# Staging of the first group's y, a third room of raw weights, and the place of the down weights' sums in a layer of attention and feed-forward

## The edit

The first group's y is staged in the same way as the second's: one piece of the first or second group is turned in each of the units 4 to 25 (before: the second group's in the units 13 to 17 and 20 to 25, the first's directly in 18 to 27 and at the end), and reloads come in eighths, the first group's in the units 18 to 25. Raw weights have three rooms: group 0's go into the room that the weights' sums take later, groups 1 and 2 into the old two; group 1 is loaded in unit 30. The down weights' chunks go with groups 2 to 7. The tiles of the down weights wd22, wd11 and wds21 have other places, and their loads come at other points of the last two steps.

```diff
-RELOADS = 4
-STAGE_UNITS = (13, 14, 15, 16, 17, 20, 21, 22, 23, 24, 25)
+RELOADS = 8
+STAGE_UNIT = 4
...
-    wrow1 = [at(f"wrow1{i}", o * KB, ...) for i, o in enumerate((186, 154))]
-    wrow2 = [at(f"wrow2{i}", o * KB, ...) for i, o in enumerate((170, 174))]
-    wrow3 = [at(f"wrow3{i}", o * KB, ...) for i, o in enumerate((178, 166))]
+    wrow1 = [at(f"wrow1{i}", o * KB, ...) for i, o in enumerate((186, 154, 190))]
+    wrow2 = [at(f"wrow2{i}", o * KB, ...) for i, o in enumerate((170, 174, 194))]
+    wrow3 = [at(f"wrow3{i}", o * KB, ...) for i, o in enumerate((178, 166, 198))]
...
-    wd22 = wd_comp("wd22", (170, 178, 186))
-    wd11 = wd_comp("wd11", (154, 174, 190))
-    wds21 = wd_comp("wds21", (194, 166, 30))
+    wd22 = wd_comp("wd22", (154, 174, 166))
+    wd11 = wd_comp("wd11", (170, 178, 190))
+    wds21 = wd_comp("wds21", (194, 186, 30))
...
+    def w_room(k):
+        return (k + 1) % 2 if k else 2
...
             if u == NU - 4:
                 e.wait_ge(pe_k, K_MM * NU)
                 load_w(0)
                 load_w3(0)
+            if u == NU - 2:
+                load_w(1)
+                load_w3(1)
...
-        load_w(1)
-        load_w3(1)
-        for k in range(1, KW):
+        load_w(2)
+        load_w3(2)
+        for k in range(2, KW):
...
-            n = 2 * (k - 3)
-            wst_too = 3 <= k <= 8
+            n = 2 * (k - 2)
+            wst_too = 2 <= k <= 7
             if k == 2:
                 e.wait_ge(dve_y, Y_DONE[1] - 2)
-                e.wait_ge(yz_out, 16 * PIECES[1])
-            if k == 3:
+                e.wait_ge(pe_gu, pe_done(0, "x31", 1))
+                e.wait_ge(yz_out, 16 * (PIECES[0] + PIECES[1]))
+            if k == 2:
...
-            if LEAD <= u < GSTEPS:
-                y_piece(0, u - LEAD)
-            if u == GSTEPS - 2:
-                y_piece(0, PIECES[0] - 1)
-            if u - 1 in STAGE_UNITS:
-                keep_piece(1, STAGE_UNITS.index(u - 1))
-            if u in STAGE_UNITS:
-                turn_piece(1, STAGE_UNITS.index(u))
+            if 0 < u - STAGE_UNIT <= PIECES[0] + PIECES[1]:
+                keep_piece(*divmod(u - STAGE_UNIT - 1, PIECES[0]))
+            if 0 <= u - STAGE_UNIT < PIECES[0] + PIECES[1]:
+                turn_piece(*divmod(u - STAGE_UNIT, PIECES[0]))
+            if LEAD <= u < LEAD + RELOADS:
+                reload(0, u - LEAD)
...
-            if it == L:
-                e.wait_ge(pe_gu, pe_done(L - 1, "x23", 1))
-                e.wait_ge(pool_w, W_OPS * (summed(KW) - 1))
-                load_wd(9)
-                load_wd(10)
-                load_wd(11)
...
-            if it == L:
-                e.wait_ge(pool_w, W_OPS * summed(KW))
-                e.wait_ge(pe_gu, pe_done(L, "d1a", 1))
-                load_wd(12)
-                load_wd(13)
...
             if it == L:
                 e.wait_ge(pe_gu, pe_done(L, "r13", 1))
+                e.wait_ge(pool_w, W_OPS * summed(KW))
+                load_wd(12)
+                load_wd(13)
+                load_wd(15)
                 load_y(0)
                 load_y(1)
-                load_wd(15)
                 load_wd(16)
...
             store_h(it, o[4])
+            if it == L - 1:
+                e.wait_ge(pool_w, W_OPS * (summed(KW) - 1))
+                e.wait_ge(pe_gu, pe_done(it, "d3a", 1))
+                load_wd(9)
+                load_wd(10)
+                load_wd(11)
```

More of the change, by code:

```diff
@@ L179, in build_program @@
     wdx_dram = nc.dram_tensor("wdx", [12, P, 7, 512], BF16, kind="Internal")
-    yt_dram = nc.dram_tensor("ytd", [2, P, ND, 1536], BF16, kind="Internal")
+    yt_dram = nc.dram_tensor("ytd", [3, P, ND, 1536], BF16, kind="Internal")
     h_dram = nc.dram_tensor("hdram", [P, NH, NU * P], BF16, kind="Internal")
@@ L224, in build_program @@
     TK = [at(f"tk{i}", o * KB, [P, 512], F32) for i, o in enumerate((166, 168))]
-    wrow1 = [at(f"wrow1{i}", o * KB, [P, 2, 2, 4, P], BF16) for i, o in enumerate((186, 154))]
-    wrow2 = [at(f"wrow2{i}", o * KB, [P, 2, 2, 4, P], BF16) for i, o in enumerate((170, 174))]
-    wrow3 = [at(f"wrow3{i}", o * KB, [P, 2, 2, 4, P], BF16) for i, o in enumerate((178, 166))]
+    wrow1 = [at(f"wrow1{i}", o * KB, [P, 2, 2, 4, P], BF16) for i, o in enumerate((186, 154, 190))]
+    wrow2 = [at(f"wrow2{i}", o * KB, [P, 2, 2, 4, P], BF16) for i, o in enumerate((170, 174, 194))]
+    wrow3 = [at(f"wrow3{i}", o * KB, [P, 2, 2, 4, P], BF16) for i, o in enumerate((178, 166, 198))]
     def w_tile(name, o):
@@ L248, in build_program @@
             [at(f"ys2{j}", o * KB, [P, 4, 512], BF16) for j, o in enumerate((14, 18, 22, 26, 30, 34, 38, 158, 162))]]
-    yz = [at("yz1", 204 * KB, [P, ND, P], BF16), at("yz2", 116 * KB, [P, ND, P], BF16)]
+    yz = [at(f"yz{i}", o * KB, [P, ND, P], BF16) for i, o in enumerate((204, 204, 116))]
     FB = 2 * 428 * 4
@@ L285, in build_program @@
     xt_in = [sem(f"xt_in{i}") for i in range(NXT)]
-    w_in = [sem(f"w_in{i}") for i in range(2)]
+    w_in = [sem(f"w_in{i}") for i in range(3)]
     wd_in = [[sem(f"wd_in{i}{n}") for n in range(3)] for i in range(7)]
@@ L392, in y_tiles @@
         return p1, p2, p3, q1, q2, q3
+    def w_room(k):
+        return (k + 1) % 2 if k else 2
     def w_raws(k):
-        b = k % 2
+        b = w_room(k)
         return (wrow1[b][:, 0], wrow1[b][:, 1], wrow2[b][:, 0], wrow2[b][:, 1], wrow3[b][:, 0], wrow3[b][:, 1])
     def w_loads(k):
-        return 48 * (k // 2 + 1)
+        return 48 * sum(1 for i in range(k + 1) if w_room(i) == w_room(k))
     def stored(n, slot):
@@ L592, in free @@
                 e.wait_ge(dve_m, m_done(i, out))
-            e.wait_ge(w_in[k % 2], w_loads(k))
-            e.wait_ge(yt_in[g], 16 * (RELOADS if g else PIECES[0]))
+            e.wait_ge(w_in[w_room(k)], w_loads(k))
+            e.wait_ge(yt_in[g], 16 * RELOADS)
             if it == 0:
@@ L1301, in load_w @@
         def load_w(k):
-            b, hg = k % 2, W_GROUPS[k][0]
+            b, hg = w_room(k), W_GROUPS[k][0]
             e.dma_start(out=wrow2[b][:], in_=wgu_d.ap()[3 * hg + 1]).then_inc(w_in[b], 16)
@@ L1499, in load_x @@
                         ).then_inc(xr_in[sl], 16)
[L1501 to L1505, removed]
         def staged(g, n):
-            return 16 * ((g - 1) * PIECES[1] + n)
+            return 16 * (sum(PIECES[:g]) + n)
         def turn_piece(g, n):
@@ L1514, in turn_piece, with reload @@
                 e.wait_ge(yz_out, staged(g, n))
-            e.dma_start_transpose(yz[g - 1][:], ybf_dram.ap()[r * P:(r + 1) * P, :]).then_inc(yz_in, 16)
+            e.dma_start_transpose(yz[g][:], ybf_dram.ap()[r * P:(r + 1) * P, :]).then_inc(yz_in, 16)
         def keep_piece(g, n):
             e.wait_ge(yz_in, staged(g, n + 1))
-            e.dma_start(out=yt_dram.ap()[g - 1, :, :, n * P:(n + 1) * P], in_=yz[g - 1][:]).then_inc(yz_out, 16)
-        def reload(g, part):
+            e.dma_start(out=yt_dram.ap()[g, :, :, n * P:(n + 1) * P], in_=yz[g][:]).then_inc(yz_out, 16)
+        def reload(g, dc):
             e.wait_ge(yz_out, staged(g, PIECES[g]))
-            dc = slice(2 * part, 2 * part + 2)
-            e.dma_start(out=yraw[g][:, dc, :], in_=yt_dram.ap()[g - 1, :, dc, 0:P * PIECES[g]]
-                        ).then_inc(yt_in[g], 16)
+            e.dma_start(out=yraw[g][:, dc, :], in_=yt_dram.ap()[g, :, dc, 0:P * PIECES[g]]).then_inc(yt_in[g], 16)
         def transpose(u):
@@ L1566, in sp_program @@
         e.wait_ge(pe_sc, NU)
-        reload(1, 0)
-        reload(1, 1)
+        for dc in range(4):
+            reload(1, dc)
         store_y(NU - 3)
         store_y(NU - 2)
-        reload(1, 2)
-        reload(1, 3)
+        for dc in range(4, RELOADS):
+            reload(1, dc)
         store_y(NU - 1)
@@ L1643, in sp_program @@
             store_h(it, o[1])
-            if it == N_A - 3 or it == N_A - 2:
-                reload(2, 2 * (it - N_A + 3))
-            if it == L:
-                e.wait_ge(pool_w, W_OPS * summed(KW))
-                e.wait_ge(pe_gu, pe_done(L, "d1a", 1))
-                load_wd(12)
-                load_wd(13)
+            if 0 <= N_A - 1 - it < 3:
+                reload(2, 3 * (it - N_A + 3))
             store_h(it, o[2])
@@ L1665, in sp_program @@
             store_h(it, o[4])
+            if it == L - 1:
[4 more added lines that the diff above has]
+                load_wd(11)
             store_h(it, o[5])
-            if it == N_A - 3 or it == N_A - 2:
-                reload(2, 2 * (it - N_A + 3) + 1)
+            if 0 <= N_A - 1 - it < 3:
+                reload(2, 3 * (it - N_A + 3) + 1)
             store_h(it, o[6])
+            if 0 < N_A - 1 - it < 3:
+                reload(2, 3 * (it - N_A + 3) + 2)
             if it == L:
```

## The computation

```python
def attn(x, Wq, Wk, Wv, Wo):
    q, k, v = x @ Wq, x @ Wk, x @ Wv
    scores = where(causal_mask, -inf, q @ k.T)
    return softmax(scores * 1024 ** -0.5) @ v @ Wo

def ffn(x, w_gate, w_up, w_down):          # int32 weights, scaled by 1/127
    gate, up = x @ wg.T, x @ wu.T
    return (silu(gate) * up) @ wd.T

x = layernorm(x + attn(x, Wq, Wk, Wv, Wo))
x = layernorm(x + ffn(x, w_gate, w_up, w_down))
```

## Baseline

| | us |
|---|---|
| median of 3 runs | 1406.63 (1404.88 to 1407.33) |
| the profiled execution's own time | 1405.28 |
| its span, slowest of 8 cores | 1403.7 (cores 1392.5 to 1403.7) |
| TensorE busy | 1363.2 (97%) |
| VectorE, ScalarE, GpSimd busy | 861.8, 353.9, 573.8 |
| mean granted TensorE clock of the cores | 0.992 to 0.996 of full speed |

### Its profile

The page is one execution under the profiler, slowest core; times in us unless marked ns, Lnnn a source line. Parts: engine busy times, 40 slices in busy tenths (PEclk is TensorE's granted clock), DMA queues, the critical chain, the costliest instruction groups (busy, mean ns, idle before and its releaser), DMA issues.

```text
span 1403.7 us, 23124 instructions; the slowest of 8 cores (1392.5 to 1403.7 us)
## 1 busy us (share of the span) xinstructions
PE 1363.2 (97%) x7136; PEld 693.1 (49%) x7136; DVE 861.8 (61%) x1371; ACT 353.9 (25%) x635; POOL 573.8 (41%) x498
## 2 busy tenths in 40 slices
PE   6999999999999998999999998999999899999997
PEld 2476555564564454555555544444444344444443
DVE  0466655445654465667676665536767667777775
ACT  1132222222221111433433332124243212222221
POOL 5004422224411112688788989057999000000000
PEclk9999999999999999999999999999999999999999
DMA  9943955479998997689999998439763986666662
GB/s 143 165 99 78 166 131 118 104 135 206 214 180 180 196 238 120 112 179 155 178 167 179 171 174 187 88 79 203 183 144 102 256 259 189 205 204 197 197 213 78
DMA packets 229225, 230.65 MB, mean 164 GB/s; under 512 B 104304, under 2 KB 191856, under 8 KB 228080
## 3 DMA queue, kind: packets, MB, share of 16 engines
q1 hardware_dynamic: 207504, 158.37, 43.7%
q0 software_dynamic: 21600, 70.79, 30.4%
HBM read 178.52 MB, written 84.15 MB: 187 GB/s over the span
## 4 chain that ended last, share of the span: by engine, by line
PE 86%; DMA 7%; POOL 3%; issue 1%; SPq 1%; DVE 1%; ACT 0%; DVEq 0%; POOLq 0%; ACTq 0%
PE PS L566 29%; PE PS L707 19%; PE PS L518 8%; PE PS L542 7%; PE PS L585 6%; PE PS L439 6%; PE PS L431 6%; PE PS L422 4%; DMA wrow<-wgu 1%; DMA ytd<-yz 1%; DMA hb<-hdram 1%; DMA wk<-wkt 1%; SPq L1537 1%; DMA yz<-ybf 1%; DMA ybf<-xr 1%
## 5 line engine op out<-in xcount | busy, mean ns | idle before, releaser
L566 PE MATMUL PS<-ys,w_x 128*128 128x428 bf16 (+1 forms) x960 | 198.6, 355 | 2.7 <-POOL w_x L1350 1.3
L566 PEld LDWEIGHTS PS<-ys,w_x 128*128 128x128 bf16 x960 | 93.2, 97 | 95.0 <-issue 5.1
L566 PE MATMUL PS<-yraw,wrow 128*128 128x428 bf16 (+1 forms) x640 | 132.9, 355 | 0.0
L518 PE MATMUL PS<-xT,qT 128*128 128x512 bf16 (+3 forms) x640 | 124.7, 347 | 0.0
L542 PE MATMUL PS<-v,ET 128*128 128x512 bf16 x544 | 122.3, 379 | 0.4 <-issue 0.4
L804 ACT ACTIVATE sa<-PS 128x428 f32<-128x428 f32 x144 | 71.5, 530 | 201.9 <-PE PS L566 111.7
L585 PE MATMUL PS<-yraw,wrow 128*128 128x428 bf16 (+1 forms) x576 | 116.1, 364 | 3.6 <-DMA wrow<-wgu 3.6
L1101 DVE TENSOR_TENSOR hsa<-PS,sa 128x428 bf16<-128x428 f32 x144 | 82.4, 596 | 52.9 <-ACT sa L804 30.0
L566 PE MATMUL PS<-ys,w_r 128*128 128x428 bf16 (+1 forms) x480 | 106.8, 358 | 2.3 <-POOL w_r L1324 1.4
L1049 DVE TENSOR_REDUCE nmax<-PS 128x1 f32<-128x128 f32 (+15 forms) x32 | 41.3, 1291 | 89.1 <-PE PS L518 89.1
L566 PEld LDWEIGHTS PS<-yraw,wrow 128*128 128x128 bf16 x640 | 62.5, 98 | 60.7 <-issue 0.8
(11 more groups left out here) (149 smaller groups left out, 2215.7 us busy)
## 6 DMA issues: line engine op xcount, KB each, us to landing
wrow<-wgu POOLq DMA_DIRECT2D x54, 512.0 KB, 11.2
hb<-hdram SPq DMA_DIRECT2D x16, 1536.0 KB, 10.4
xr<-x SPq DMA_DIRECT2D x32, 512.0 KB, 5.3
ydram<-xr SPq DMA_DIRECT2D x32, 512.0 KB, 5.8
xd<-ydram SPq DMA_DIRECT2D x32, 512.0 KB, 6.9
out<-xd SPq DMA_DIRECT2D x31, 512.0 KB, 3.1
hdram<-hsa SPq DMA_DIRECT2D x120, 107.0 KB, 6.0
wdx<-wst POOLq DMA_DIRECT2D x12, 896.0 KB, 6.2
```

The source lines that it names most:

```text
L518: mm = e.matmul(bank(c, w), q[:, dc, j * P:(j + 1) * P], xT[(4 * s + c) % NXT][:, dc, 0:w], start=dc == 0, stop=dc == ND - 1)
L566: mm = e.matmul(bank(k, t), wt[:, h, dc, :], y[:, dc, :], start=start and dc == 0, stop=dc == 3, skip_group_check=not start)
```

## Expected

TensorE was taken to bound the kernel; 1406.6 - 13.7 (large hole) - 4 (raw-weight wait) + 4 (staging in short units) = 1393 us, range 1386 to 1401.

## On the chip

The kernel now needs 1.5% more time.

The changed kernel takes 1424.6 us against 1406.4 us before. The ratio of the means (1427.4 and 1406.2 us) is 1.015, 95% interval 1.0105 to 1.0195; that of the medians is 1.013. The kernel is slower, where 1393 us was forecast. The times in this part are taken over the undisturbed executions; one of the four of the changed kernel had a die at a lower clock (with it the median is 1428.82 us).

The account below looks back on a forecast made before the run.

Parts of the forecast that it names:

- TensorE sets the end: Whole kernel: TensorE is busy 1363.2 of 1403.7 us, so gains come only where it stands still or runs slower.
- The hole at 830 to 880 us: 15-product steps: GpSimd's two down-weight chunks delay the next sums; moving them one group sooner closes it nearly whole, 13.7 us.
- The second hole: At 520 to 540 us TensorE waits for the second group's raw weights; loading them before attention ends gains 4 us.
- Staging in the short units: Shortest attention units: staging on the shared SyncE queue delays x loads; 2 us lost there, 2 us in the first sequence's.
- the moved reads of down weights: Down weights' reads at new points: expected to land in time before the first down block, counted as nothing.
- The way in which the forecast saw the kernel end slower: Some ten short units wait 2 us each, taking back 20 us, about 1409 us; slower by over 0.2% 0.04.

## Afterwards

### Why the prediction was wrong

The change made the kernel slower, 1424.6 against 1406.4 us (1.3% in the medians, 1.5% in the means), where 1393 us was forecast. Two points lose the most, and the forecast had neither as a loss. The first, the largest in the mean of the cores, is the reload of the third group's y: its last eighth is issued as the third group's first step begins, every core waits 7.9 to 11.4 us for it and runs at the slow clock behind it, 12.6 us in all. With this reload alone back in the earlier steps the kernel took 1418.3 and 1424.1 us in two executions, which is not clear of noise, but the mean of the cores' spans was 1404.2 and 1406.0 us, against 1414.9, 1423.7 and 1416.6 us with the late reload. It eats the whole gain of making the down weights' sums one group sooner. The second, the largest in the measured time, is one that the forecast put down as a gain: the second group's raw weights, loaded in attention's unit 30. A burst of three 512 KB loads on GpSimd's queue holds the next transpose of exponentials on SyncE for 10 to 20 us, where the transposes of the same last units took 1.3 to 5.5 us before; one such burst, at 455 us, had always been there and TensorE never waited for it, the second, some 18 us behind it, finds no slack. TensorE waits 2.4 to 9.7 us at a time for the last transposes, and on core 7 it then ran at half clock for a while. It costs 7.5 us in the mean of the cores; with this load alone back behind attention the kernel took 1415.7 us, 8.9 us less, no core waited for the exponentials, and that loss was 0.1 us.

Point by point:

- TensorE sets the end, and gains come only from its idle and slow stretches: right. Its busy time is 1364.4 us after, 1363.2 before.
- The hole at 830 to 880 us should close nearly whole, for 13.7 us: it did close, and its size was about right. TensorE stood still for 10.5 us there in the mean of the cores, and ran at a lower clock behind it. But the gain was too large: that part alone, on the kernel before, gave 6.3 us (1398.3 us), and 7.8 us in the mean of the cores in its stage. The step that failed is that nothing was set against the gain. GpSimd, with chunks to make already in group 2, runs behind in every group from there on, and TensorE has new waits of about 1 us each, 2.6 to 7.7 us in all, where it had none for GpSimd.
- The second hole, at 520 to 540 us, a wait for raw weights, was counted at 4 us: the wait went, but was worth 2.0 us in the mean (54.1 to 52.1 us). What those 1.5 MB would meet at their new place was not in the sum; this step, which counted the early load as pure gain, failed. On core 1 the DMA share of the kernel before is 0.93 to 1.03 in ten of the eleven windows of 20 us from 300 to 520 us, so there was little free time to move a load into.
- Staging in the short units was counted at 4 us of loss: right in kind, 5.3 us in size (3.7 in the first sequence, 1.6 in the second). With the old staging alone put back the units are level with before. The kernel as a whole then took 1423.0 us, since the loss at attention's end grew from 7.5 to 9.9 us and the 15-product stretch from 320.4 to 323.3 us. The mechanism named for it, late loads of x, is the one seen: in the first short unit that falls behind, VectorE waits 5.4 us for x, and TensorE 3.3 us for VectorE.
- The reload of the third group's y was left out of the sum, though the change spreads it over three steps instead of two; this is the other step that failed. With the reload back in the earlier steps the 15-product stretch fell from 320.4 to 309.8 us and the plain steps behind it from 64.1 to 62.1. That is why the stretch looks unchanged (+1.0 us) although the hole in it is closed.
- Nothing was counted for the moved reads of down weights: down took 2.7 us more (292.1 against 289.4 us). With the early load, the late reload and the new staging undone it took 293.2 us, and with the old rooms and load points of the down weights as well 288.4 us.

The parts account for the outcome. With the early load, the late reload and the new staging undone the kernel took 1401.2 us, and with the down weights' loads put back too 1398.8 us, which is what the sooner sums alone had given (1398.3 us). The times of the slowest core do not add up part by part, but the spans averaged over cores and executions do, within 2.2 us: the changed kernel has 1418.4 us, undoing one part takes off 13.3 (the late reload), 9.4 (the early load) or 4.9 us (the staging), 27.6 in all, and undoing the three together 25.4 us. The way in which the forecast saw the kernel end slower (20 us from waits for x, exponentials and y in ten short units) had the right resource, SyncE's queue and the DMA engines, but not the place: most of the loss is at two points, where a stage's last data arrives.

Why the transposes take so long behind those loads is not settled. What the runs show is that one follows the other, and that a plain load is held as well: with the old staging it was a load of x that took 9.6 to 12.3 us to issue on the eight cores behind the second burst. The Trainium skill, page "DMA: Bandwidth & Descriptors", section "Issuing engines are not separate DMA queues", says that transfers started by different engines end up on the same 16 DMA engines and interleave. The trace fits it (DMA share 0.99 at 480 to 500 us while TensorE waits). Why one instruction is held so long and the next ones less, no run here tells.

### What to carry to other kernels

A load that is moved to hide its own wait must be priced at the place it goes to: look at which transfer there the critical engine waits for, and whether an earlier burst has already used up its slack. When reloads are cut finer, check when the last piece is issued, not when the first one is. And a stage whose length did not change can hold a gain and a loss of 8 to 10 us each; single edits on either kernel show them.

### What was unexpected of the hardware

- A burst of three loads of raw weights (512 KB each, int32 in DRAM, bf16 in SBUF) on GpSimd's queue is followed by a DMA transpose that takes 9.8 to 13.5 us to issue on SyncE's queue, and 20.6 us on one core, where the median transpose of exponentials takes 1.5 us. In the kernel before it is so too (10.5 to 13.5 us on the eight cores). Not only transposes are held: with the old staging it was a plain 512 KB load, for 9.6 to 12.3 us.
- The wait of 9.71 us on core 7 ended at 503.52 us, and the granted clock from 500 to 520 us was 0.82, so the wait cost more than itself.
